# Window attention: the low part and the second keys move to VectorE, the reciprocal to ScalarE, and the pixels are centred as they are written

## The diff under test

The low part of the pixels goes from GpSimd to VectorE. The copy of the second octet's keys goes from ScalarE to VectorE. VectorE's reciprocal is gone; ScalarE makes a logarithm and an exponential in its place, with one table set for both. High and low parts and the values' input are of centred pixels (minus the group mean) and all three weights are scaled, so the biases and the two products that made them are gone. Every engine has a new order of stages; TensorE's values come one unit behind and ahead of the scores, the attended values three behind, the projection four behind. The scores' weights are 49 columns wide where they were 64. The special order of the last four units is gone. The statistics' store shares a buffer, and the early share of the statistics is 22 strips, not 26.

```diff
-    EARLY = 26
+    EARLY = 22
...
@@ gpsimd
-            def low_part(u):
-                pool.wait_ge(s_xh, u + 1)
-                pool.tensor_tensor(xn_low[:, u % RING, :], unit_pixels(u), plain(xn_high[:, u % RING, :]),
-                                   ALU.subtract).then_inc(s_low, 1)
...
-            steps([(sum_halves, -2), (sum_heads, -2), (next_low_part, 1), (normalise_attention, -3)])
+            steps([(normalise_attention, -1), (sum_halves, 0), (sum_heads, 0)])
@@ scalar
-                act.activation(xn_high[:, u % RING, :], unit_pixels(u), ACT.Copy).then_inc(s_xh, 1)
+                act.activation(xn_high[:, u % RING, :], unit_pixels(u), ACT.Identity,
+                               bias=minus_mean[:, :]).then_inc(s_xh, 1)
+            act.preload_act_table_set("natural_log_exp_and_others")
...
+            def log_of_denominator(u):
+                act.wait_ge(s_den, u + 1)
+                act.activation(rden[:, u % 2, :], den[:, u % 2, :], ACT.Ln).then_inc(s_ln, 1)
+            def reciprocal(u):
+                act.wait_ge(s_ln, u + 1)
+                act.activation(rden[:, u % 2, :], rden[:, u % 2, :], ACT.Exp,
+                               scale=-1.0).then_inc(s_r, 1)
...
-            steps([(copy_first_k, 0), (copy_first_q, 0), (copy_second_q, 0), (copy_second_k, 0),
-                   (normalise, -2), (copy_attended, -4), (next_high_part, 2), (exp, -1),
-                   (copy_first_v, -2), (copy_second_v, -2)], NUNIT - 1)
+            steps([(centre, -3), (copy_second_q, -2), (next_high_part, 0), (log_of_denominator, -4),
+                   (reciprocal, -4), (copy_attended, -5), (copy_first_v, -3), (copy_second_v, -3),
+                   (exp, -3), (copy_first_k, -1), (copy_first_q, -1)])
@@ tensor
-                            mm = pe.matmul(ps_s[j * HALF:(j + 1) * HALF, h, a * N:(a + 1) * N],
-                                           keys[rows, u % RING, t:t + HALF],
+                            mm = pe.matmul(ps_s[j * HALF:j * HALF + N, h, a * N:(a + 1) * N],
+                                           keys[rows, u % RING, t:t + N],
                                            queries[rows, u % RING, t:t + N], start=True, stop=True)
...
-            def step(turn, t):
-                first_k(t)
-                first_q(t)
-                with pe.If(turn >= ATTEND_FROM):
-                    project_second(t - 5)
-                second_q(t)
-                second_k(t)
-                with pe.If(turn >= ATTEND_FROM):
-                    attend(t - 4)
-                scores(t)
-                with pe.If(turn >= VALUES_FROM):
-                    first_v(t - 2)
-                    second_v(t - 2)
-                    project_first(t - 4)
+            def even_unit(turn):
+                first_k(0)
+                first_q(0)
+                with pe.If(turn >= 2):
+                    project_first(0 - PROJECT_BEHIND)
+                    project_second(0 - PROJECT_BEHIND)
+                second_q(0)
+                second_k(0)
+                with pe.If(turn >= 2):
+                    attend(0 - ATTEND_BEHIND)
+                with pe.If(turn >= 1):
+                    banks_read(s_q_copied[1])
+                    first_v(0 - VALUES_BEHIND)
+                    banks_read(s_k_copied[1])
+                    second_v(0 - VALUES_BEHIND)
+                scores(0)
...
@@ vector
+            def low_part(u):
+                dve.wait_ge(s_xh, u + 1)
+                dve.scalar_tensor_tensor(xn_low[:, u % RING, :], unit_pixels(u), minus_mean[:, :],
+                                         plain(xn_high[:, u % RING, :]), ALU.add,
+                                         ALU.subtract).then_inc(s_low, 1)
+            def copy_second_k(u):
+                dve.wait_ge(s_k_ps, 2 * (LEAD + u + 1))
+                dve.wait_ge(s_s, LEAD + u - RING + 1)
+                dve.tensor_copy(keys[:, u % RING, TOK:UTOK], ps_odd[:, 0:TOK]).then_inc(s_k_copied[1], 1)
...
-                dve.reciprocal(rden[:, u % 2, :], den[:, u % 2, :]).then_inc(s_r, 1)
...
-            steps([(add_first_residual, -5), (add_second_residual, -5), (reciprocal, -2),
-                   (low_of_attended, -4), (max_of_heads, 0), (subtract_max, 0)])
+            steps([(max_of_heads, -3), (add_first_residual, -6), (add_second_residual, -6),
+                   (subtract_max, -3), (copy_second_k, -2), (next_low_part, 0), (low_of_attended, -5)])
```

More of the change, by code:

```diff
@@ L48, in window_attention_groupnorm_kernel @@
     LATE_STEPS = 4
-    BETWEEN, VAR, DEV, GROUP_STEPS = 2, 3, 4, 6
-    COEF_STEPS = 2
-    PADS = 15
+    BETWEEN, VAR, DEV, GROUP_STEPS = 2, 3, 4, 5
+    PADS = 14
     LEAD = 2
-    TAIL = NUNIT - 4
-    LEAD_P = (LEAD + 2, LEAD + 1)
-    VALUES_FROM, ATTEND_FROM = 1, 2
+    TURNS = NUNIT // 2
+    ZERO_TURN = 2
+    VALUES_BEHIND, ATTEND_BEHIND, PROJECT_BEHIND = 1, 3, 4
     ctx = ExitStack()
@@ L108, in window_attention_groupnorm_kernel @@
         half = sb("half", [P, 2, PN])
+        bn = half[:, :, :].rearrange("p a n -> p (a n)")[:, 0:COUNTS * 6].rearrange("p (a t) -> p a t", t=6)
         den = sb("den", [P, 2, PN])
         rden = sb("rden", [P, 2, PN])
-        att_high = sb("att_out_high", [P, 2, PAIRS, 2, N], FP32R)
-        att_low = sb("att_out_low", [P, 2, PAIRS, 2, N], FP32R)
+        att_high = sb("att_out_high", [P, RING, PAIRS, 2, N], FP32R)
+        att_low = sb("att_out_low", [P, RING, PAIRS, 2, N], FP32R)
         ps_s = pb("ps_scores", [P, NH, BANK])
@@ L197, in loads_before, with steps @@
             return (2 if s < SLOTS else 3) - (s % SLOTS == counted[-1])
[L201 to L207, removed]
+        def steps(stages):
             offsets = [offset for _, offset in stages]
-            for t in range(-max(offsets), end):
+            for t in range(-max(offsets), NUNIT - min(offsets)):
                 for stage, offset in stages:
@@ L237, in _ @@
             sp.wait_ge(s_bn, STRIPS).then_inc(s_warm, 1)
[L238 to L243, removed]
+            for s in range(STRIPS - 1):
+                sp.wait_ge(s_o_ps, LEAD + (s + 1) * UPS + 1)
                 sp.dma_start(out[:, s * STRIP:(s + 1) * STRIP],
@@ L249, in _ @@
                     load(s - 1 + SLOTS)
[L250 to L257, removed]
+            for g in range((STRIPS - 1) * PIECES, STRIPS * PIECES):
+                if g < 2 * (NUNIT - 1):
+                    sp.wait_ge(s_o_ps, LEAD + NUNIT)
+                else:
+                    sp.wait_ge(s_done, g - 2 * (NUNIT - 1) + 1)
+                sp.dma_start(out[:, g * TOK:(g + 1) * TOK],
+                             octet_pixels(g)).then_inc(s_st[SLOTS - 1], 16)
+            for slot in range(SLOTS - 1):
+                sp.wait_ge(s_st[slot], 32)
+            sp.wait_ge(s_st[SLOTS - 1], 16 * (1 + PIECES))
         @block.gpsimd
@@ L342, in high_part, with centre, next_high_part @@
                 act.wait_ge(s_k_ps, 2 * (LEAD + u - RING + 1))
-                act.activation(xn_high[:, u % RING, :], unit_pixels(u), ACT.Copy).then_inc(s_xh, 1)
+                act.activation(xn_high[:, u % RING, :], unit_pixels(u), ACT.Identity,
+                               bias=minus_mean[:, :]).then_inc(s_xh, 1)
+            act.preload_act_table_set("natural_log_exp_and_others")
             act.wait_ge(s_w, 48)
             act.activation(w_proj_high[:, :], w_proj[:, :], ACT.Copy).then_inc(s_ph, 1)
[L347 to L360, removed]
+            act.wait_ge(s_minus, 1)
+            high_part(0)
+            act.wait_ge(s_coef, 1)
+            act.activation(w_parts[:, 0, :], w_qkv[:, 0:2 * C], ACT.Copy,
+                           scale=coef[:, :]).then_inc(s_wh, 1)
+            act.activation(w_values[:, :], w_qkv[:, 2 * C:3 * C], ACT.Copy,
+                           scale=coef[:, :]).then_inc(s_wv, 1)
+            def centre(u):
                 loaded(u)
                 act.wait_ge(s_v_ps, 2 * (LEAD + u - RING + 1))
-                act.activation(unit_tokens(u), by_window(unit_pixels(u)), ACT.Identity,
-                               scale=coef[:, 0:1], bias=coef[:, 1:2]).then_inc(s_xn, 1)
+                act.activation(xn[:, u % RING, :, 0:N], by_window(unit_pixels(u)), ACT.Identity,
+                               bias=minus_mean[:, :]).then_inc(s_xn, 1)
+            def next_high_part(u):
+                if u > 0:
+                    high_part(u)
             def copy_q(u, o, ps, copied):
@@ L452, in keep_warm, with clear_scores @@
                               start=True, stop=True)
+            def clear_scores():
+                for h in range(NH):
+                    pe.matmul(ps_s[:, h, 0:PN], queries[:, 0, 0:C], queries[:, 0, 0:PN],
+                              start=True, stop=True)
             def normalisation():
                 pe.wait_ge(s_warm, 1).then_inc(s_warm, -1)
-                keep_warm(WARM_COUNT)
+                clear_scores()
+                keep_warm(WARM_COUNT - NH)
                 pe.wait_ge(s_warm, 1).then_inc(s_warm, -1)
```

(84 more changed lines are left out.)

212 lines of the change are left out of this document (56 added, 156 removed).

## What the kernel has to compute

```python
def _gn(v, G=32, eps=1e-5):              # group norm over 4 channels x all pixels
    ...
    return ((g - m) / jnp.sqrt(s + eps)).reshape(v.shape)

def _L0_conv_ref(x, w_qkv, w_proj):      # 7x7 windows, 4 heads of 32 channels
    ...
    qkv = jnp.einsum('bcxy,oc->boxy', xw, w_qkv).reshape(Bwin, 3 * C, N)
    ...
    scores = jnp.einsum('bnhd,bmhd->bnmh', q, k) * scale
    attn = jax.nn.softmax(scores, axis=-1)        # the last axis is that of the heads
    out = jnp.einsum('bnmh,bmhd->bnhd', attn, v)
    ...
    out = jnp.einsum('bchw,oc->bohw', out, w_proj)

x = x + _L0_conv_ref(_gn(x), L0_conv_w_qkv, L0_conv_w_proj)
```

## The kernel as it stood

| what | before |
| --- | --- |
| time, median of 3 runs | 641.93 us (641.65 to 643.4) |
| span of the profiled execution, slowest core | 641.1 us |
| the other cores | 639.0 to 640.9 us |
| busy: PE, PEld, DVE, ACT, POOL | 569.9, 523.9, 576.0, 459.5, 537.3 us |
| granted TensorE clock from 150 us on | 1.00 |
| one step of the loop (scores' weight loads begin at 302.23 and at 310.51 us) | 8.28 us |
| last step's scores, from their first product to the end of the span | 617.75 to 641.1 us |

### One profiled run, no edit

One profiled execution on the slowest core, in us unless ns is written; L12 is line 12 of the kernel. 1 busy time (PEld: TensorE's weight loads), 2 busy tenths in 40 slices (PEclk: granted clock), 3 DMA queues, 4 the chain that ended last, 5 costly groups with the idle time before them and its releaser, 6 DMA issues. The chain is left out here.

```text
span 641.1 us, 42151 instructions; the slowest of 8 cores (639.0 to 641.1 us)
## 1 busy us (share of the span) xinstructions
PE 569.9 (89%) x19201; PEld 523.9 (82%) x19201; DVE 576.0 (90%) x524; ACT 459.5 (72%) x643; POOL 537.3 (84%) x277
## 2 busy tenths in 40 slices
PE   0863177899999999999999999999999999999997
PEld 0563146899999999999999999999999999999985
DVE  2877874899999999999999999999999999999986
ACT  0001005888888888888888888888888888888883
POOL 9002003899999999999999999999999999999993
PEclk9976677999999999999999999999999999999999
DMA  8999920001333333333333333311111111000013
GB/s 236 330 324 322 326 90 1 1 1 50 100 101 100 100 101 101 100 101 101 100 100 101 101 100 101 100 51 51 51 50 50 51 50 50 37 39 38 38 75 128
DMA packets 13276, 64.85 MB, mean 101 GB/s; under 512 B 1472, under 2 KB 3392, under 8 KB 13248
## 3 DMA queue, kind: packets, MB, share of 16 engines
q1 hardware_dynamic: 13248, 64.56, 31.2%
HBM read 38.86 MB, written 25.69 MB: 101 GB/s over the span
## 5 line engine op out<-in xcount | busy, mean ns | idle before, releaser
L317 POOL TENSOR_TENSOR att<-expd,rden 128x1568 f32<-128x1568 f32 x63 | 223.0, 3540 | 0.0
L735 DVE RECIPROCAL rden<-den 128x392 f32<-128x392 f32 x64 | 166.6, 2603 | 12.1 <-POOL den L310 5.5
L283 POOL TENSOR_TENSOR xn_low<-pixels,xn_high 128x784 fp32r<-128x784 f32 x64 | 119.0, 1860 | 42.5 <-ACT xn_high L343 42.5
L303 POOL TENSOR_TENSOR half<-expd 128x784 f32<-128x784 f32 x64 | 120.9, 1889 | 8.9 <-ACT expd L410 8.7
L529 PE MATMUL ps_scores<-queries,keys 32*64 32x49 f32 x8448 | 103.7, 232 | 22.7 <-issue 10.8
L720 DVE TENSOR_REDUCE smax<-ps_scores 128x392 f32<-128x1568 f32 x64 | 113.8, 1778 | 10.8 <-PE ps_scores L529 10.8
L529 PEld LDWEIGHTS ps_scores<-queries,keys 32*64 32x64 f32 x8448 | 96.9, 133 | 31.1 <-issue 31.1
L727 DVE TENSOR_TENSOR expd<-smax,ps_scores 128x1568 f32<-128x1568 f32 x64 | 114.4, 1787 | 2.2
L539 PEld LDWEIGHTS ps_out<-att,values 49*32 49x32 f32 x7936 | 78.6, 105 | 23.9 <-issue 23.9
L410 ACT ACTIVATE expd<-expd 128x1568 f32<-128x1568 f32 x64 | 96.2, 1503 | 0.8 <-DVE expd L727 0.8
L539 PE MATMUL ps_out<-att,values 49*32 49x49 f32 x7936 | 85.6, 213 | 5.8 <-issue 4.3
(11 more groups left out here) (81 smaller groups left out, 975.0 us busy)
## 6 DMA issues: line engine op xcount, KB each, us to landing
pixels<-x SPq DMA_DIRECT2D x47, 784.0 KB, 19.5
out<-pixels SPq DMA_DIRECT2D x30, 784.0 KB, 5.0
out<-pixels SPq DMA_DIRECT2D x8, 196.0 KB, 2.1
pixels<-x SPq DMA_DIRECT2D x4, 196.0 KB, 21.2
w_qkv<-w_qkv_t SPq DMA_DIRECT2D x1, 192.0 KB, 8.7
w_proj<-w_proj_t SPq DMA_DIRECT2D x1, 64.0 KB, 8.7
group<-group_mean SPq DMA_DIRECT2D x1, 64.0 KB, 8.9
```

The lines of the kernel that those rows point to most:

```text
L283: pool.tensor_tensor(xn_low[:, u % RING, :], unit_pixels(u), plain(xn_high[:, u % RING, :]), ALU.subtract).then_inc(s_low, 1)
L303: pool.tensor_tensor(half[:, :, :], a[:, 0:2, :], a[:, 2:4, :], ALU.add).then_inc(s_half, 1)
L317: pool.tensor_tensor(att[:, u % RING, :, :], expd[:, u % EXPS, :, :], rden[:, u % 2, :].unsqueeze(1).broadcast_to([P, NH, PN]), ALU.mult). ...
L735: dve.reciprocal(rden[:, u % 2, :], den[:, u % 2, :]).then_inc(s_r, 1)
```

## Expected

The prediction took GpSimd to hold the step at 8.28 us before and TensorE to bound it after, at 8.2 or just under: 641.9 - 6 (loop) + 1 (drain) = 637 us, with 8 in 10 between 628 and 648.

## On the chip

The kernel now needs 1.4% more time.

The kernel after took 650.49 and 651.32 us where the kernel before took 641.79 (median of 4 runs): ratio 1.0139, 95% interval 1.0114 to 1.0165. It is 1.4% slower where 0.8% faster had been predicted, and outside the predicted 628 to 648 us. Two more runs of the kernel after, at 717.74 and 718.84 us, are not in that ratio. In them one or two cores took 716 to 717 us at a granted clock no lower than the others' (0.960 and 0.961 against 0.955 to 0.963), so it is no loss of clock. Runs in which the cores of a die were granted less clock (0.80 to 0.92 on average) took longer, one of the kernel before too (694.64 us), and enter no ratio.

The account below looks back on a forecast made before the run.

Parts of the forecast that it names:

- GpSimd, at 148.5 us of 150, held the step: Loop: GpSimd runs back to back and holds the step at 8.28 us; the change frees it and VectorE.
- VectorE's low part, estimated at 0.9 us: Loop, VectorE: the low part it gains was priced like the attended low part; VectorE's step comes to about 6.9 us.
- GpSimd's 6.4 us per step: Loop, GpSimd: losing the 1.86 us low part, its work falls to about 6.4 us per step.
- ScalarE would hold at about 7.8 us per step: Loop, ScalarE: one 0.59 us copy less, two passes of at most 1.2 us more; from 7.15 to about 7.8.
- the ring of attention, sums, logarithm and exponential: Loop, GpSimd and ScalarE: a new cycle of 6.4 plus 1.2 us plus hand-overs, about 8.0 us, under the step.
- TensorE, left as the bound: Loop: same products and shape changes, so the step comes to 8.2 us or just under; 6 us saved.
- the scores' loads: Loop, TensorE: score weights narrow from 64 to 49 columns, estimated to save 0.1 us per step.
- the drain costs 1 us: Kernel's end: GpSimd normalises the last attention in about 3.5 us where VectorE took 1.79; about 1 us given back.
- the strongest way to a slower kernel: Loop: ScalarE's fixed order of eleven stages passes waits around the ring; step 8.4 us, kernel 650; chance of slower 0.22.

## Review

### Why the prediction was wrong

**Main cause.** The kernel became 9.1 us slower (650.9 against 641.8) in two places. On the median core 5.8 us came in the loop and 3.4 in the drain, and the start gave 2.6 back; the slowest core, which sets the time, lost 5.0 and 5.3 us there and gained 1.8. In the loop VectorE and GpSimd were relieved, but TensorE was nearly the bound as well, and its new order put the jump back to the loop's head right behind the scores. There the jump costs 0.46 us (8.55 against 8.09 us) in every second step, 0.23 us per step, more than the 0.18 us by which the step without a jump shrank (8.27 to 8.09). The steady step thus went from 8.27 to 8.33 us, 3.8 us over 63 steps; another 2 us were lost in the first steps, whose cause stays open. With three projection products put between the scores and the jump the loop fell from 521.7 to 515.2 us and the kernel from 650.9 to 647.1; with six of them the gap at the head was gone entirely. By these rows a jump that costs nothing would make the loop about 14 us shorter (63 times 0.23, an estimate).

**Point by point.**

- *That GpSimd, at 148.5 us of 150, held the step and would be freed, and VectorE with it:* right. In the kernel before TensorE made steps of 8.20 us where it had fallen behind, while GpSimd kept 8.28. They are at 125.6 and 126.4 us now. VectorE's low part, estimated at 0.9 us, takes 1.03, its copy 0.57 (0.59 assumed). GpSimd's 6.4 us per step were too low; it is busy 7.0, since beside VectorE's low part its attention takes 4.1 us in place of 3.54.
- *That ScalarE would hold at about 7.8 us per step:* right in kind; it is busy 134.2 us of 150, 7.45 us per step. Logarithm and exponential take 0.52 and 0.53 us, and no table load shows between them.
- *That the ring of attention, sums, logarithm and exponential, at about 8.0 us, wouldn't bind:* it doesn't, though GpSimd waits for nothing else. The 1.2 to 1.3 us for which it stands before the attention are the logarithm and the exponential, so they are part of the ring and no slack. The slack is in the attention: it begins 0.2 to 0.5 us behind the start of the low part, and ends 3.4 us behind the low part's end however early it began. With 3.52 us for it, as it takes undisturbed, the ring comes to about 7.7 us (an estimate: 3.52 and 1.89 and 1.03 for GpSimd, 1.3 for the rest). And the step became shorter, 8.21 us on average, when only TensorE's order was changed. The kernel without the logarithm, meant to settle it, did not: the other rhythm set in.
- *That TensorE, left as the bound, does the same work in 8.2 us or just under:* this is the step that failed. Its products do take 8.09 us, better than forecast, and the scores' loads fell from 1.44 to 1.32 us, as estimated. But the sum was made of products alone and put the jump at nothing. In the kernel before it does cost nothing that shows: it stands behind sixteen value products and three projection products, and the next load follows 0.18 us behind the last, as without a jump. In the new order 128 tiny products stand ahead of it, and 0.46 us are exposed. The mean step is 8.33 us.
- *That the drain costs 1 us:* right in direction, mis-sized; it cost 3.4. GpSimd's normalisation of the last unit in place of VectorE's was one part, and ScalarE stands 3.0 us for unit 63's sum before it copies unit 62. With both put back the drain took 24.5 us, against 26.5 and 23.1. What was left lies behind the start of the last attended values (9.1 us against 7.3): VectorE's low part of 0.97 us between copy and projection, and TensorE's clock, granted at the lower of its two levels (0.50, 1.2 of 2.4 GHz) for the last attended values and projections, after TensorE had stood for 4.8 us. How much each of these two costs was read from rows and not tested alone.
- *That nothing changes at the start:* the sum had no term for it, and it became 2.6 us shorter.
- *That the strongest way to a slower kernel was ScalarE's fixed order passing on its waits (8.4 us a step, 650 us):* the time came out there, but for another reason, so that was luck. ScalarE does pass on a wait: in every second step its logarithm begins 0.18 us behind the sum, not 0.03, as its queries' copy had waited for TensorE. But the attention ends 3.4 us behind the low part's end in both kinds of step, and TensorE shows no wait for ScalarE in the loop.
- *What was not foreseen at all:* the second rhythm. VectorE's low part reads two inputs in SBUF. Begun ahead of GpSimd's attention it takes 1.03 us; begun behind it, it takes 3.4 to 4.1 and ends 0.83 us behind the attention. VectorE is then busy 195.7 us of 200 and is the bound (step 9.9 us), and the order stayed so in every later step of the traced core. The spans of 716 to 717 us in two of the four runs of the kernel after fit it, each with one or two cores. The Trainium skill, "SBUF — State Buffer", section "Who interferes with whom", says that a VectorE instruction with two SBUF inputs contends with a GpSimd instruction that reads SBUF, that the contention is an exclusive lock, and that the order of issue decides who blocks. The traces agree: 3.98 against 1.03 us on VectorE where it begins second, and 3.94 to 4.27 against 3.52 us on GpSimd where that does. With the logarithm taken out, which made GpSimd's attention ready 0.57 us earlier, all eight cores ran so, at 704 to 711 us. An added wait that let GpSimd begin only once the low part had been issued didn't prevent it.

**Left open.** Why a jump hides behind large products and not behind small ones; only that it does is shown. Why some steps with a jump take 8.8 to 9.8 us in some cores, mostly between 150 and 300 us (their scores' loads then last up to 2.6 us, for 1.32); what moved a core into the second rhythm in one run and not in another; and the 2 us of the loop's first steps.

### What to carry to other kernels

Where TensorE is near the bound, its loop's jump is work too: look at the first product behind it, and let the body end in large products, which hide it, and not in many small ones; and don't let the body outgrow what it holds now, for four units in it in place of two took the kernel from 651 to 908 us. Before relieving an engine, ask what the next-fullest needs by itself, its gaps included. When work moves between VectorE and GpSimd, look for instructions with two SBUF inputs and compare their starts: a margin of 0.2 to 0.5 us decided between 1.0 and 4.0 us, run by run and core by core.

### What was new about the hardware

- A jump of TensorE's sequencer costs about 0.46 us behind 128 small products, 0.24 behind three of 392 columns (8.33 against 8.09 us), and nothing visible behind six, nor behind sixteen products of 128 columns and three of 392.
- Two instructions, each with two inputs in SBUF, took turns: VectorE's low part, begun second, ended 0.83 us behind GpSimd's attention, and the attention, begun second, ended 3.4 us behind the low part, whatever the start of the second was.
- A wait with an increment, put behind an instruction on VectorE, fired before that instruction had begun, while the copy ahead of it was still running (GpSimd, released by it, began 0.26 us before the low part). It told that something was issued, not that it had begun.
- ScalarE's copy of 128x392 from PSUM took 588 ns with a bias read from SBUF and 498 ns as a plain copy; from SBUF, 128x784 took 951 ns with such a bias and 846 without.
